# Two groups of TensorE work change places in a gated low-rank FFN loop

### What is the reference?

```python
x = x + layernorm(attn(layernorm(x)))              # first loop
x = x + layernorm(ffn(layernorm(x)))               # second loop

def ffn(feats, A, B, w_gate, wt_w, wt_b, wd_w, wd_b, scale):   # E, L, C = 6, 100, 1024
    logits = x @ w_gate                            # top 1 of 6 experts, its softmax is 1
    tokens = einsum('elr,erc->elc', A, B)
    attn = softmax(einsum('nc,elc->nel', x, tokens) * C ** (-0.5))
    val = einsum('elc,dc->eld', tokens, wt_w) + wt_b
    delta_f = einsum('nel,eld->ned', attn[:, :, 1:], val[:, 1:, :])
    delta = (einsum('ned,cd->nec', delta_f + x, wd_w) + wd_b) * scale[0]
    return feats + log(sum(exp(delta) * gates))
```

### Which lines change?

The delta group of tile i (30 matmuls, then two for the bias) is issued right behind the transposes of the probabilities of tile i, ahead of the transposes of hn of tile i+1. Before, it was issued behind them. Its waits, its operands and its number of instructions stay, and so do the order of work on VectorE, ScalarE and the queues.

```diff
--- before.py
+++ after.py
@@ -939,6 +939,26 @@
                 W("scalar", v2s, lm[("var4", i - 1)])
                 lm[("istd4", i - 1)] = ln_istd(8)
 
+            W("tensor", s_dn, lm[("maTh", i)])
+            for p in range(3):
+                if p == 2:
+                    W("tensor", v2t, lm[("maT", i)])
+                lo = (B_maTh, B_maTh, B_maTl)[p]
+                ro = (B_vwh, B_vwl, B_vwh)[p]
+                for k in range(5):
+                    kc = ELC[k]
+                    lhs = ap16(lo + k * 128, 128, 0, kc)
+                    for s in range(2):
+                        rhs = ap16(ro + k * 1024 + s * 512, 512, 0, kc)
+                        op("tensor", lambda t, o=psA[:, s * 512:(s + 1) * 512], l=lhs, r=rhs:
+                           t.matmul(o, l, r, start=False, stop=False))
+            for s in range(2):
+                v = op("tensor", lambda t, o=psA[:, s * 512:(s + 1) * 512],
+                       r=a16[0:2, X_wdbh + s * 512: X_wdbh + (s + 1) * 512]:
+                       t.matmul(o, ones2b[:], r, start=False, stop=True),
+                       t2v if s == 1 else None)
+            lm[("dl", i)] = v
+
             if i + 1 < NT:
                 W("tensor", v2t, lm[("hn", i + 1)])
                 W("tensor", s_dn, lm[("exp", i)])
@@ -966,26 +986,6 @@
                                                              ap16(B_hnTh + 512, 512),
                                                              ALU.subtract), v2t)
                 lm[("hnT", i + 1)] = v
-
-            W("tensor", s_dn, lm[("maTh", i)])
-            for p in range(3):
-                if p == 2:
-                    W("tensor", v2t, lm[("maT", i)])
-                lo = (B_maTh, B_maTh, B_maTl)[p]
-                ro = (B_vwh, B_vwl, B_vwh)[p]
-                for k in range(5):
-                    kc = ELC[k]
-                    lhs = ap16(lo + k * 128, 128, 0, kc)
-                    for s in range(2):
-                        rhs = ap16(ro + k * 1024 + s * 512, 512, 0, kc)
-                        op("tensor", lambda t, o=psA[:, s * 512:(s + 1) * 512], l=lhs, r=rhs:
-                           t.matmul(o, l, r, start=False, stop=False))
-            for s in range(2):
-                v = op("tensor", lambda t, o=psA[:, s * 512:(s + 1) * 512],
-                       r=a16[0:2, X_wdbh + s * 512: X_wdbh + (s + 1) * 512]:
-                       t.matmul(o, ones2b[:], r, start=False, stop=True),
-                       t2v if s == 1 else None)
-            lm[("dl", i)] = v
 
             if i > 0:
                 W("vector", s_dn, lm[("istd4", i - 1)])
```

### What did one profiled run look like?

The page is one execution under the profiler, slowest core; times in us unless marked ns, Lnnn a source line. Parts: engine busy times, 40 slices in busy tenths (PEclk is TensorE's granted clock), DMA queues, the critical chain, the costliest instruction groups (busy, mean ns, idle before and its releaser), DMA issues.

```text
span 3122.8 us, 34690 instructions; the slowest of 8 cores (3115.2 to 3122.8 us)
## 1 busy us (share of the span) xinstructions
PE 2716.6 (87%) x12914; PEld 1235.2 (40%) x12914; DVE 1381.7 (44%) x2191; ACT 554.9 (18%) x1089; POOL 52.2 (2%) x102
## 2 busy tenths in 40 slices
PE   2670999999999999999999999958989898988896
PEld 2330344444444444444444444424444444444442
DVE  3445334435353443535344353524454545455554
ACT  0000111111111111111111111103233333233332
POOL 0000000000000000000000000000000000000000
PEclk9985898989989898998989899879999999999998
DMA  2145000000000000000000000040101010101000
GB/s 55 55 147 208 1 28 14 27 14 27 14 14 28 14 28 14 28 14 14 28 14 28 14 28 14 14 153 14 41 28 41 28 42 28 41 28 39 30 35 28
DMA packets 27222, 113.90 MB, mean 36 GB/s; under 512 B 6443, under 2 KB 6732, under 8 KB 25261
## 3 DMA queue, kind: packets, MB, share of 16 engines
q1 hardware_dynamic: 16062, 67.12, 7.0%
q0 software_dynamic: 10416, 36.17, 2.9%
q10 hardware_dynamic: 576, 8.39, 0.7%
HBM read 68.67 MB, written 42.85 MB: 36 GB/s over the span
## 4 chain that ended last, share of the span: by engine, by line
PE 75%; DVE 11%; ACT 5%; issue 4%; DMA 3%; DVEq 1%; ACTq 0%; SPq 0%; POOL 0%; POOLq 0%
PE psA L523 13%; PE psA L567 11%; PE psA L549 11%; PE psA L982 8%; PE psA L782 7%; PE psB L536 5%; PE psB L549 5%; ACT a L856 2%; PE psB L608 2%; PE psB L605 2%; PE psB L633 2%; PE psA L513 2%; PE psA L948 2%; DVE stats L797 2%; PE psA L349 2%
## 5 line engine op out<-in xcount | busy, mean ns | idle before, releaser
L523 PE MATMUL psA<-a 128*128 128x512 bf16 x1536 | 413.4, 438 | 0.0
L549 PE MATMUL psA<-a 128*128 128x512 bf16 x1536 | 394.2, 379 | 0.0
L567 PE MATMUL psA<-a 128*128 128x512 bf16 x1536 | 337.1, 379 | 0.0
L846 PE MATMUL psA<-a 128*128 128x512 bf16 x1536 | 336.7, 379 | 0.0
L523 PEld LDWEIGHTS psA<-a 128*128 128x128 bf16 x1536 | 165.9, 109 | 260.6 <-issue 131.7
L982 PE MATMUL psA<-a 128*128 128x512 bf16 (+1 forms) x960 | 249.4, 424 | 1.0 <-ACT a L900 1.0
L549 PE MATMUL psB<-a 128*128 128x512 bf16 x768 | 228.4, 379 | 0.0
L549 PEld LDWEIGHTS psA<-a 128*128 128x128 bf16 x1536 | 150.5, 98 | 181.0
L567 PEld LDWEIGHTS psA<-a 128*128 128x128 bf16 x1536 | 147.9, 98 | 187.1 <-issue 13.6
L782 PE MATMUL psA<-a 128*128 128x512 bf16 (+1 forms) x1536 | 221.2, 290 | 0.0
L846 PEld LDWEIGHTS psA<-a 128*128 128x128 bf16 x1536 | 148.3, 98 | 177.6
(11 more groups left out here) (151 smaller groups left out, 2588.4 us busy)
## 6 DMA issues: line engine op xcount, KB each, us to landing
a<-x SPq DMA_DIRECT2D x32, 512.0 KB, 4.1
hscr<-a POOLq DMA_DIRECT2D x32, 512.0 KB, 4.9
a<-hscr SPq DMA_DIRECT2D x32, 512.0 KB, 3.2
out<-a POOLq DMA_DIRECT2D x32, 512.0 KB, 2.9
a<-w SPq DMA_DIRECT2D x4, 2048.0 KB, 9.5
a<-w ACTq DMA_DIRECT2D x4, 2048.0 KB, 8.3
a<-wt SPq DMA_DIRECT2D x8, 512.0 KB, 4.2
a<-wd SPq DMA_DIRECT2D x8, 512.0 KB, 3.6
```

Source lines behind the costliest of these rows:

```text
L523: t.matmul(o, l, r, start=False, stop=False))
L549: t.matmul(o, l, r, start=False, stop=b), t2v if last else None)
L567: r=rhs, b=stp: t.matmul(o, l, r, start=False, stop=b),
L846: r=rhs, a=stt: t.matmul(o, l, r, start=a, stop=False),
```

### How long did it take before?

| | us |
|---|---|
| time, median of 3 runs | 3126.01 (3126.0 to 3127.44) |
| time of the profiled execution | 3124.35 |
| span of its slowest core | 3122.8 |
| spans of the 8 cores | 3115.2 to 3122.8 |
| PE busy | 2716.6 (87%) |
| DVE busy | 1381.7 (44%) |
| ACT busy | 554.9 (18%) |
| mean granted TensorE clock, all cores | 0.901 to 0.902 |

### Did it help?

| | before | changed |
|---|---|---|
| time of the profiled execution, us | 3124.35 | 3156.76 |
| span of the slowest core, us | 3122.8 | 3155.2 |
| spans of the 8 cores, us | 3115.2 to 3122.8 | 3149.9 to 3155.2 |
| PE busy, us | 2716.6 | 2721.9 |
| mean of the undisturbed executions, us | 3126.3 (7) | 3161.3 (4) |

The changed kernel is 1.1% slower, about 35 us of 3126. Some executions of both kernels were disturbed (the cores of one die ran at a lower granted clock), and ratios and readings here leave those out. The profiled execution of the changed kernel is the fastest of its four undisturbed ones.

The account below looks back on a forecast made before the run. TensorE was taken to bound the second loop; +1.0 us for each of 31 tiles, +32 us on 3126, gave near 3157 us, range 3120 to 3169 (slower 0.76, within 0.2% 0.06, faster 0.18).

Parts of the forecast that it names:

- The old gap: Second loop, between probability and hn transposes: TensorE's 3.0 us wait per tile shrinks to about 1.1 us, 1.9 us less.
- The four VectorE operations of the split: Before the next scores: the split, 3.1 us, loses delta's cover, so TensorE waits 2.9 to 3.0 us a tile.
- The sum: Second loop, both gaps together: net +1.0 us for each of 31 tiles, +32 us.
- The fall of the clock: Behind the 3 us gap: costs 1.7 us a tile, moving from transposes and delta to score matmuls, a wash.
- The short gap ahead of delta: Between probability transposes and delta: the 1.1 us wait for ScalarE's cast alone should not cause a clock fall.
- The strongest way to the other side: Neither gap lowers the clock: each tile gets back about 1.5 us, pays 1.0, about 3111 us; chance of faster 0.18.

### Why was the prediction right, and where its sum was short?

The main cause of the slowdown is that TensorE, which sets the pace of the second loop, now stands still for longer in each of 31 tiles. Before, it waited 3.01 us for hn, the normalized rows of the next tile that VectorE writes (94.0 us in all). Now it waits 0.98 us for ScalarE's cast before the delta group, and 2.98 us before the scores of the next tile, until VectorE has split the transposed hn into its high and low halves (31.5 and 92.5 us). The cover that delta gave to the split is gone, which costs 3.15 us a tile, counted from the start of the hn transposes to the start of the next needed work (4.06 us in place of 0.91 us). The cover that it gives to the making of hn is worth 2.03 us. With twelve matmuls whose results nobody reads put into the 3 us gap of each order, so that the clock stayed at 1.00, the changed order was still 34.3 us longer over the second loop (959.6 against 925.3 us, means of eight cores), just as it was without them (1014.6 against 980.3 us). That accounts for the measured slowdown: the ratio of 1.0112 makes 35 us of 3126 us.

Point by point:

- The old gap would shrink to about 1.1 us, the time of the cast. It shrank to 0.98 us. The hn transposes then started without a wait, as said. The prediction took this for the only gap of a tile. There was a small one too, before the probability transposes (up to 0.8 us), but it came to 15.6 us in all before and 15.5 us after, so nothing of the change hung on it.
- The four VectorE operations of the split would stand open ahead of the scores, 2.9 to 3.0 us. It was 2.98 us. The estimate came from the one place where the order already ran that way, the prologue with its 3.4 us, less the four transposes that the split no longer waits for.
- The sum, +1.0 us a tile and 32 us in all, was a little small. The waits alone grew by 29.0 us, about 0.95 us a tile, and the loops of the two orders differ by 34.3 us, 1.11 us a tile. The term that was missing: the wait before the scores is counted from the end of the eight hn transposes, 1.09 us after their start, but with delta behind them delta had started 0.91 us after it. From the start of the transposes to the next needed work it is 4.06 us instead of 0.91 us. That makes 0.18 us a tile on top of the wait, 5.6 us in all, and takes the sum to the measured size. That the forecast of 3157 us met the profiled execution (3156.76 us) to the microsecond is luck: that was the fastest of four undisturbed ones, and their mean is 3161.3 us.
- The fall of the clock would move from transposes and delta to the scores at no net cost. It did. The clock had been 0.57 in the 4.0 us behind the old gap, which is the 1.2 GHz level for most of it. In the tile read from the changed kernel it was 0.50 in the first 4.0 us of the scores behind the new gap, the 1.2 GHz level all through. In both orders TensorE had stood still for about 3 us before. A mean score matmul went from 290 to 331 ns and a mean delta matmul from 424 to 379 ns. Filling the gap took 55.0 us off the second loop of either order (means of eight cores), 1.8 us a tile, where the prediction had 1.7. The Trainium skill, TensorE: Matmul & The Clock Gate, section "HAM oscillation — how this bites in real kernels", describes a wait that returns in each iteration, throttles the clock each time and costs half of the throttled time. The traces agree: with 0.57 granted over 4.0 us of work behind the old gap 1.7 us are lost, and filling the gap gave back 1.8 us a tile. But in the changed kernel part of the low stretch lies in the gap itself (0.81 granted over its 3 us) and costs nothing.
- The short gap ahead of delta would not lower the clock. It didn't: the granted clock was 1.00 through delta and the transposes of the tile read, and the mean delta matmul took 379 ns, against 381 ns with the 3 us gap filled and the clock at 1.00.
- The strongest way to the other side was that neither gap would lower the clock, which would have made the kernel faster. The runs show how much hung on it, and that the prediction priced it a little low: it gave back 1.5 us a tile and ended at 3111 us, where the changed order with its 3 us gap filled, and so with no fall, took 3105.4 us. With the second gap cut from 2.98 to 1.38 us by letting the scores start on the first half of the split, the clock was at 0.98 over most of the loop and the span 3061.9 us, under the 3122.8 us of before. Of the 93.3 us of gain over the changed kernel about 50 us were waiting time, and the 44 us left over fit the clock.

The idea behind the move was half right: delta is good cover for the 3 us that hn takes. With only its first two thirds (20 matmuls) ahead of the hn transposes, and the last third with the bias behind them, it covered most of both waits. They fell to 0.98 and 0.84 us, the clock stayed at 1.00, and the span was 3031.3 us, 91.5 us under before: 37.6 us of shorter gaps, and about 55 us of low clock that was no longer paid.

### What carries over to other kernels?

A block of work that is moved into one gap leaves the place where it stood, so list what ran under it there on the other engines before counting the gap as won; here the block covered 3 us in either place, and the move also opened a second, shorter gap. Where a block is long enough for two waits, split it between them. Count what a wait costs from start to start of the needed work, as the idle time that a profile gives can leave out a part (0.18 us a tile here). Price a gap by its own length and by what the clock does behind it: at about 3 us of standing still in every tile the low clock cost 1.8 us more a tile, and both orders paid it, so it did not decide between them, but it more than doubled what closing the gap was worth (91.5 us, of which 37.6 us were waiting time).

### What did the hardware show beyond what was expected?

- Twelve matmuls per tile whose results nobody reads made the old order faster by 53 us (3069.5 against 3122.8 us of span), though they add 372 matmuls: the work behind the gap ran at the full clock. In the changed order they took 51.5 us off the span (3103.7 against 3155.2 us).
- A gap of 1.38 us behind the transposes still let the clock fall now and then (0.98 over the loop on the slowest core, 0.98 to 1.00 over the eight), one of 0.84 us behind the delta matmuls did not (1.00 on all eight). What makes the difference, the length or the kind of work ahead of it, was not separated.
